# Slot tables of a routed feed-forward layer: made with slots on partitions and spread by TensorE, exponential of the choices on GpSimd, order of the stage between attention and the slots changed

### What is the reference?

```python
x = x + xattn(layernorm(x), ctx, pad_mask, sub_mask)       # 16 batches x 128 tokens, D = 256, 16 heads
xf = layernorm(x)                                          # 2048 x 256
ys = geglu(xf @ Ws1 + bs1) @ Ws2 + bs2                     # shared, hidden 512
top_val, top_idx = top_k((xf @ Wr + br) / TAU, 2)          # router, 12 experts
top_w = softmax(top_val)
for each expert e of a token:                              # hidden 768
    yr += top_w[e] * (geglu(xf @ We1[e] + be1[e]) @ We2[e] + be2[e])
x = x + ys + yr
```

### What was edited?

The tables are no longer made as 43 columns alike on all partitions (128x473 elements a step), but with the slot number on the partition (128x33 at most, three columns as the result). TensorE multiplies each column, repeated over 128 columns, by an identity, which puts the three rows of 43 numbers on all partitions, in PSUM, and VectorE makes the tables from there. The exponential of the choices moves from ScalarE to GpSimd, as a power of e. In the stage between attention and the slots, products of group 0 stand ahead of the last pair's router steps on TensorE; gates and subtractions of group 0 ahead of the last layer norm, and that ahead of the row numbers, on VectorE; the last reciprocal root ahead of one more scattered tile on GpSimd; and `x_lo(0)` ahead of the rows of the output on VectorE.

```diff
@@ TensorE
+            def slot_rows():
+                pe.wait_ge(slots_ready, 1)
+                for j in range(3):
+                    last = pe_.matmul(ps_t[:, 1, j * SLOTS:(j + 1) * SLOTS], slot_col[:, j:j + 1].broadcast_to([P, P]),
+                                      const[:, C_ID:C_ID + SLOTS], start=True, stop=True)
+                last.then_inc(rows_spread, 1)
...
-            pe.wait_ge(xb_free, PAIR_STEPS_END)
-            router("r", PAIRS - 1, PAIR_STEPS_END, 1)
             pe.wait_ge(normed, B)
             chunk_down(0, 0, SH)
             chunk_down(0, 1, SH)
+            pe.wait_ge(xb_free, PAIR_STEPS_END)
+            router("r", PAIRS - 1, PAIR_STEPS_END, 1)
+            chunk_down(0, 2, SH)
             router("l", PAIRS - 1, PAIR_STEPS_END + 1, 1, PAIR_STEPS_END + 1)
-            chunk_down(0, 2, SH)
...
                 chunk_down(g, 2, SH)
+                if g == RANKS_IN:
+                    slot_rows()
@@ ScalarE
+            hidden_high(0, 2)
             router("r", PAIR_STEPS_END, 1)
-            hidden_high(0, 2)
...
-                else:
-                    sc.wait_ge(gap_ready, 1)
-                    act.activation(ex[:, :], ex[:, :], ACT.Exp).then_inc(ex_ready, 1)
@@ VectorE
-            def slot_experts():
-            def slot_places():
-            def slot_starts():
-            def tile_tables():
+            def slot_columns():
                 vec.tensor_copy(tab_cum[:, :], cum_e[:, :])
+                part = const[:, C_PART:C_PART + 1]
+                chain(vec.tensor_scalar(past[:, 0, :], cum_e[:, 0:E - 1], part, None, ALU.is_le))
+                vec.tensor_tensor(past[:, 1, :], past[:, 0, :], const[:, C_STEP:C_STEP + E - 1], ALU.mult)
+                chain(vec.tensor_tensor(past[:, 2, :], past[:, 0, :], tiles_e[:, 0:E - 1], ALU.mult))
+                chain(vec.tensor_reduce(slot_col[:, :], past[:, :, :], AX.X, ALU.add))
+                chain(vec.scalar_tensor_tensor(slot_f[:, :], slot_col[:, 2:3], -1.0, part, ALU.mult, ALU.add))
+                vec.scalar_tensor_tensor(slot_col[:, 2:3], slot_col[:, 0:1], float(REGION // P), slot_f[:, :],
+                                         ALU.mult, ALU.add).then_inc(slots_ready, 1)
...
+            def slot_tables():
+                ve.wait_ge(rows_spread, 1)
+                expert, place, row = (ps_t[:, 1, j * SLOTS:(j + 1) * SLOTS] for j in range(3))
+                vec.tensor_scalar(tab_row[:, :], row, float(P), None, ALU.mult)
+                vec.tensor_copy(tab_ring[:, :], place)
+                vec.tensor_scalar(tab_need[:, :], expert, 2.0, None, ALU.add)
+                vec.tensor_scalar(sel_ind[:, :], expert, const[0:P, C_ROW:C_ROW + 1], None,
+                                  ALU.is_equal).then_inc(tables_ready, 1)
...
-            ve.wait_ge(xb_free, LAST_R + 3)
-            row_numbers(1)
             hidden_low(0, 0)
-            ln2_apply(PAIRS - 1)
             hidden_low(0, 1)
             chunk_gate(0, 2)
             chunk_gate(0, 3)
+            ln2_apply(PAIRS - 1)
+            ve.wait_ge(xb_free, LAST_R + 3)
+            row_numbers(1)
...
             hidden_low(1, 2)
+            tile_counts()
+            slot_columns()
             x_group_lo(2)
             chunk_gate(1, 3)
-            tile_counts()
             hidden_low(1, 3)
...
             hidden_low(2, 0)
-            slot_experts()
+            slot_tables()
             chunk_gate(2, 1)
             hidden_low(2, 1)
-            slot_places()
-            slot_starts()
             chunk_gate(2, 2)
             hidden_low(2, 2)
-            tile_tables()
             chunk_gate(2, 3)
             hidden_low(2, 3)
+            x_lo(0)
             out_places()
             out_rows(0)
             out_rows(1)
-            x_lo(0)
@@ GpSimd
-            for t in range(3, 7):
+            for t in range(3, 6):
                 scatter(t)
             rstd(ln2_var, ln2_rs, mv2, ve2, rs2, PAIRS - 1, pstep2)
-            scatter(7)
+            for t in range(6, 8):
+                scatter(t)
...
             first_w2()
+            gp.wait_ge(gap_ready, 1)
+            pool.tensor_tensor(ex[:, :], euler[:, :], ex[:, :], ALU.pow).then_inc(ex_ready, 1)
             gp.wait_ge(tables_ready, 1)
             gp.wait_ge(out_rows_ready, 1)
             expert(1)
```

More of the change, by code:

```diff
@@ L15 @@
+import math
 import concourse.bass as bass
@@ L44 @@
 C_RANK = C_ROW + 1
-C_SLOT = C_RANK + E
-C_STEP = C_SLOT + SLOTS
+C_PART = C_RANK + E
+C_STEP = C_PART + 1
 C_REGION = C_STEP + E - 1
@@ L193, in build @@
     best = put("best", [P, TILES], f32, ub)
-    slot_e = put("slot_e", [P, SLOTS], f32, ub)
-    slot_r = put("slot_r", [P, SLOTS], f32, ub)
-    slot_f = put("slot_f", [P, SLOTS], f32, ub)
+    slot_col = put("slot_col", [P, 3], f32, ub)
+    slot_f = put("slot_f", [P, 1], f32, ub)
+    base_e = put("base_e", [P, E], f32, ub)
+    euler = put("euler", [P, TILES], f32, ub)
     rden = put("rden", [P, H], f32, ub)
@@ L216, in build @@
     ones_e = put("ones_e", [P, E], f32, rt)
-    be = [offset_of["slot_r"]]
-    base_e = put("base_e", [P, E], f32, be)
     assert rt[0] <= offset_of["mask_b"]
     rt = [offset_of["mask_b"]]
-    past = put("past", [P, SLOTS, E - 1], f32, rt)
-    past2 = put("past2", [P, SLOTS, E - 1], f32, rt)
+    past = put("past", [P, 3, E - 1], f32, rt)
     assert rt[0] <= offset_of["up_bias"] + 2 * 2 * HR * 4
@@ L272, in build @@
     out_rows_ready = sem("out_rows_ready")
+    slots_ready, rows_spread = sem("slots_ready"), sem("rows_spread")
     xt_ready, xt_hi, xt_lo = map(sem, ("xt_ready", "xt_hi", "xt_lo"))
@@ L1244, in _ @@
             vec.memset(eps[:, :], EPS).then_inc(setup_ready, 1)
+            vec.memset(euler[:, :], math.e)
             vec.memset(y_row[:, :], 0.0).then_inc(zero_ready, 1)
@@ L1531, in _ @@
             each_pair(ve, pair)
-            wide = [P, SLOTS, E - 1]
-            def over_tiles(a):
-                return a.rearrange("p (o e) -> p o e", o=1).broadcast_to(wide)
             LAST = len(BATCHES) - 1
@@ L1580, in slot_places @@
-            def slot_places():
-                chain(vec.tensor_tensor(past2[:, :, :], past[:, :, :], over_tiles(const[:, C_STEP:C_STEP + E - 1]), ALU.mult))
-                chain(vec.tensor_reduce(slot_r[:, :], past2[:, :, :], AX.X, ALU.add))
-            def slot_starts():
-                chain(vec.tensor_tensor(past2[:, :, :], past[:, :, :], over_tiles(tiles_e[:, 0:E - 1]), ALU.mult))
-                chain(vec.tensor_reduce(slot_f[:, :], past2[:, :, :], AX.X, ALU.add))
-            def tile_tables():
[L1592 to L1597, removed]
+                part = const[:, C_PART:C_PART + 1]
@@ L1600, in tile_tables @@
                                                ALU.mult, ALU.subtract))
-                vec.tensor_scalar(tab_need[:, :], slot_e[:, :], 2.0, None, ALU.add)
-                vec.tensor_scalar(sel_ind[:, :], slot_e[0:P, :], const[0:P, C_ROW:C_ROW + 1], None,
+            def slot_tables():
[5 more added lines that the diff above has]
+                vec.tensor_scalar(sel_ind[:, :], expert, const[0:P, C_ROW:C_ROW + 1], None,
                                   ALU.is_equal).then_inc(tables_ready, 1)
@@ L2090 @@
     c[:, C_RANK:C_RANK + E] = E - np.arange(E)
-    c[:, C_SLOT:C_SLOT + SLOTS] = np.arange(SLOTS)
+    c[:, C_PART] = np.arange(P)
     c[:, C_REGION:C_REGION + E] = np.arange(E) * REGION
```

### Where does the old version spend its time?

The page is one execution under the profiler, slowest core; times in us unless marked ns, Lnnn a source line. Parts: engine busy times, 40 slices in busy tenths (PEclk is TensorE's granted clock), DMA queues, the critical chain, the costliest instruction groups (busy, mean ns, idle before and its releaser), DMA issues.

```text
span 613.2 us, 14080 instructions
## 1 busy us (share of the span) xinstructions
PE 565.7 (92%) x4092; PEld 474.4 (77%) x4093; DVE 438.5 (72%) x977; ACT 283.4 (46%) x629; POOL 365.7 (60%) x419
## 2 busy tenths in 40 slices
PE   6889999999887949999999999999999999999995
PEld 5767787777676947788878888788887888889994
DVE  5779888889786675666666666666666666664777
ACT  3456667666562333344444444444444444444331
POOL 4252555420587759998929875798792980001773
PEclk8989999999797968999999999999999999999998
DMA  9951576849224422574442652545643421101443
GB/s 288 386 226 64 196 259 251 310 160 383 99 87 172 145 87 90 212 241 150 145 170 100 225 184 99 180 138 196 197 157 110 155 75 34 34 18 36 138 141 117
DMA packets 47619, 98.91 MB, mean 161 GB/s; under 512 B 4448, under 2 KB 23520, under 8 KB 47584
## 3 DMA queue, kind: packets, MB, share of 16 engines
q1 hardware_dynamic: 36192, 50.41, 23.3%
q0 software_dynamic: 10976, 47.72, 23.1%
q10 hardware_dynamic: 416, 0.33, 0.2%
HBM read 57.15 MB, written 39.19 MB: 157 GB/s over the span
## 4 chain that ended last, share of the span: by engine, by line
PE 73%; DVE 12%; POOL 5%; issue 5%; ACT 2%; DMA 1%; DVEq 0%; SPq 0%; ACTq 0%; POOLq 0%
PE ps_s L801 30%; PE ps_o L834 10%; PE ps_s L763 5%; PE ps_o L835 5%; PE ps_t L811 3%; DVE prob L1337 3%; DVE nmax L1330 2%; POOL rows_in L1935 2%; PE ps_t L596 2%; PE ps_s L579 2%; PE ps_s L585 2%; PE ps_s L811 1%; PE ps_x L822 1%; PE ps_x L521 1%; POOL ring L1832 1%
## 5 line engine op out<-in xcount | busy, mean ns | idle before, releaser
L801 PE MATMUL ps_s<-ring,xTh 128*128 (+1 forms) x516 | 153.2, 419 | 0.5 <-DVE xTl L1656 0.5
L801 PEld LDWEIGHTS ps_s<-ring,xTh 128*128 128x128 f32 x516 | 89.1, 190 | 15.9 <-issue 0.9
L1642 DVE TENSOR_TENSOR ag<-ps_s,up_bias 128x512 f32<-128x512 f32 x129 | 88.8, 688 | 13.0 <-PE ps_s L801 10.2
L834 PE MATMUL ps_o<-ring,hTh 128*128 x258 | 96.1, 410 | 0.9 <-DVE hTl L1651 0.9
L1832 POOL TENSOR_TENSOR ring<-stage,ring 128x512 fp32r<-128x512 f32 x76 | 95.5, 1290 | 1.1
L801 PE MATMUL ps_s<-ring,xTl 128*128 (+1 forms) x258 | 81.0, 395 | 0.0
L835 PE MATMUL ps_o<-ring,hTl 128*128 x258 | 72.2, 280 | 0.0
L2048 POOL DMA_INDIRECT gath<-rows_out,idx_out x32 | 31.0, 968 | 66.3 <-DMA rows_out<-y_row 56.8
L1117 ACT ACTIVATE ps_s<-ag 128x256 f32<-128x256 f32 x129 | 50.2, 389 | 38.9 <-DVE ag L1642 37.9
L1647 DVE TENSOR_TENSOR ag<-ag,ps_s 128x256 f32<-128x256 f32 x129 | 54.3, 421 | 16.1 <-ACT ps_s L1117 0.5
L1125 ACT ACTIVATE hTh<-ps_t 128x256 fp32r<-128x256 f32 x86 | 33.0, 384 | 55.5 <-PE ps_t L811 55.5
(11 more groups left out here) (271 smaller groups left out, 1216.0 us busy)
## 6 DMA issues: line engine op xcount, KB each, us to landing
rows_in<-y_row SPq DMA_DIRECT2D x8, 3328.0 KB, 12.0
stage<-in_w POOLq DMA_DIRECT2D x12, 1536.0 KB
stage<-in_w POOLq DMA_DIRECT2D x12, 768.0 KB, 5.4
up_bias<-in_bias POOLq DMA_DIRECT2D x12, 768.0 KB, 5.1
xrow<-rows_in SPq DMA_DIRECT2D x43, 128.0 KB, 2.1
rows_out<-y_row SPq DMA_DIRECT2D x43, 128.0 KB, 1.8
xn_all<-xn2p SPq DMA_DIRECT2D x8, 256.0 KB, 2.4
out<-x_all SPq DMA_DIRECT2D x16, 128.0 KB
```

Source lines behind the costliest of these rows:

```text
L801: last = pe_.matmul(ps_s[:, i, :], x[:, c, :], weights(place, off + c * 2 * HR + i * 2 * D, 2 * D), start=n == 0, stop=n == 5)
L834: pe_.matmul(ps_o[:, :], hTh[i][:, c, :], weights(place, a, 2 * D), start=i == 0 and c == 0, stop=False)
L1642: vec.tensor_tensor(ag[i][:, :, :].rearrange("p a n -> p (a n)"), ps_s[:, i, :], bias, ALU.add)\
```

### How long did it take before?

| what | value |
|---|---|
| time, median of 3 runs (lowest to highest) | 615.17 us (614.42 to 616.7) |
| profiled execution: time / span | 615.06 us / 613.2 us |
| busy share of the span | PE 92%, DVE 72%, POOL 60%, ACT 46% |
| PE, 200.00 to 216.50 us (groups 1 and 2) | busy 15.47 us of 16.50, granted clock 1.00 |
| PE, 216.50 to 229.56 us (end of group 2) | busy 5.16 us of 13.06, granted clock 0.61 |
| PE, 250 to 540 us (slots) | busy 286.08 us of 290.00, granted clock 1.00 |
| DVE, seven large table steps (L1574 to L1588), 213.97 to 221.22 us | 0.62, 0.64, 0.65, 1.74, 0.65, 0.92, 0.65 us, with a gate and a subtraction between them |
| DVE, final rows of the output (L1543 to L1551), 226.85 to 229.17 us | 0.35, 0.36, 0.35, 0.17, 0.36, 0.35, 0.17 us |
| GpSimd `rs` (L1820, power, 128x2) | 0.72 us |
| GpSimd idle before the weights of expert 1 (L1980 at 229.77 us) | 6.88 us |
| `xrow` load, issue to landing | 2.1 us |

### What happened to the run time?

Run time went down by 1.7%.

The changed kernel takes 604.35 us in the median (602.29 to 611.93), the kernel before, beside it, 615.28 us (612.45 to 616.7): a ratio of 0.9825, with a 95% interval of 0.9803 to 0.9847. The profiled execution took 602.79 us, with a span of 600.9 us.

The account below looks back on a forecast made before the run. The bound was taken as the VectorE and ScalarE chain before the slots, then the scatters, not TensorE there; slots 8.5 us sooner, less about 1 us for expert 1's weights, gave 607.5 us, range 603.5 to 611.5 us.

Parts of the forecast that it names:

- the first product of the slots: Slot 0, behind attention: its products start at about 221 instead of 229.56 us, 8.5 us sooner.
- The mechanism: Between attention and slots: waits run through VectorE's wide table steps and ScalarE's two table loads; TensorE waits 7.4 us for subtractions.
- The parts can't be added: Ahead of the first slot: it needs all scatters, issued nearly back to back, so the removed pieces can't all be had.
- The last layer norm: Before the slots: TensorE's 3.5 us wait mostly goes, the root coming about 2.5 us sooner and group 0 filling the gap.
- The load: Behind the last scatter: only GpSimd's 0.85 us wait for row numbers can go, moving it from 217.48 to about 218.8 us.
- Seven large table steps, 5.9 us: VectorE before the slots: seven wide steps leave the chain, most becoming columns of about 0.2 us each, placed earlier.
- About 1 us added by the columns ahead of the third group's subtraction (`x_group_lo(2)`): Before the slots: about 1 us is added to the chain ahead of `x_group_lo(2)`.
- The power on GpSimd inside its idle time: Before the slots: the added power fits inside GpSimd's 6.88 us of idle time.
- the strongest way to no gain: Slow power on 16 columns, expert 1's weights late, TensorE stalling for the whole gain: about 615.5 us; no separate chance given.
- the end of the sum: In the slots, TensorE 98.6% busy: nearly all 8.5 us reaches the end, less about 1 us for expert 1's weights.

### Why was the prediction right?

The forecast was 607.5 us, 603.5 to 611.5 us, with the first product of the slots 8.5 us sooner; the kernel took 604.35 us, and its first product came 9.15 us sooner. That is counted over the stage: from the start of GpSimd's reciprocal root for the last pair but one, which lies ahead of the change, to the first product of slot 0. What follows is called the rest. The mechanism held; the gain of the time, 10.9 us against 7.7 forecast, was under-sized, mostly behind the first product.

**Main cause.** The gain comes from taking the table steps, the exponential and the output rows out of the chain of VectorE and ScalarE that ended at the first slot. With all of these changed and only the old order put back the kernel took 604.0 us, against 604.35 us with the whole change and 615.28 us before. The tables carry much of it: with the old ones put back alone it took 610.36 us, and with the new tables alone 610.41 us. The exponential and the output rows, added together to those new tables in the old order, brought 610.41 to 604.0 us. The new order alone gave 610.65 us, but nothing beyond the noise once the rest was changed.

**The parts can't be added: right.** The forecast said that the removed pieces couldn't all be had, since the first slot needs all scatters. Alone, the order shortens the stage by 2.73 us, and the tables by 3.63 us; as the last part added, the order shortens it by 1.17, the exponential's move by 0.59 us. These are single profiles, and the same stage in two of them differed by 0.55 us, so the 0.59 us can't be told from nothing. The last layer norm came as forecast: its root started 2.35 us sooner behind the one before it (about 2.5 us forecast), and TensorE's 3.5 us wait for it went. After the change TensorE waits 1.52 us for the first slot's rows, whose load starts 2.12 us behind the last scatter's end; before, the load had been issued 6.7 us ahead of its use. The load was forecast 0.85 us sooner, by a wait of GpSimd ahead of the last scatters; counted from the same root it came 1.02 us sooner (40.53 against 41.55 us). The size is luck: that wait is gone, but the last scatter starts only 0.22 us sooner (37.44 against 37.66 us). The other 0.80 us lie between its end and the load, a stretch of 2.92 us before and 2.12 after, and of 1.49 to 1.51 us in the six other profiled kernels, and why it differs isn't shown.

**Seven large table steps, 5.9 us: right in size as they stood, but partly another thing.** Six of them have 128x473 elements; the first is a copy of 128x12, which took 0.62 us there and 0.17 us in the run with the old tables put back. One of the six had taken 1.74 us; the same step took 0.65 us in that run, where it didn't meet GpSimd's subtractions of weights. There, however, three steps of 43 elements took 1.28, 1.19 and 1.17 us beside those subtractions, against 0.20, 0.20 and 0.19 us before. The Trainium skill, "SBUF — State Buffer", section "SBUF: two separate sides", says that VectorE and GpSimd share one pair of ports, which a GpSimd instruction or a VectorE one with two SBUF inputs (or in a two-port mode) holds from start to end while the other waits. By it such a step can cost up to one GpSimd instruction more, and the trace agrees: 1.28 us beside subtractions of 1.3 us each, while a reduction with one input (128x473) took 0.65 us beside such subtractions as by itself. The new table steps that come last read PSUM and took 0.19 to 0.26 us, at a time when no subtraction ran on GpSimd.

**About 1 us added by the columns ahead of the third group's subtraction (`x_group_lo(2)`): wrong.** The columns ran from 201.74 to 203.23 us, and VectorE then still waited 0.93 us for ScalarE. So they delayed nothing there. TensorE's six short products for the spreading took 0.76 us.

**The power on GpSimd inside its idle time: half right, and without cost.** It took 3.14 us for 128x16, and the weights of expert 1 began 222.65 us into the span, 2.2 us after the output rows were done; so it isn't wholly inside idle time. But the strongest way to no gain, that TensorE then stalls for weights, didn't come. The profile puts a wait of 0.90 us at 301.5 us down to the weights of expert 4; the kernel before waits 0.86 us at the same place, with its weights done in time, and so does the kernel with the exponential back on ScalarE, without the power (0.87 us, 605.0 us in all).

**The step that was mis-sized: the end of the sum.** The forecast took 1 us off behind the first product, for the weights of expert 1. No run shows such a loss, and the rest is 0.99 us shorter instead. About half of that is TensorE's clock: its granted clock over slot 0 was 0.87 after and 0.75 before, behind a shorter stretch of waiting, and the 5.91 us from slot 0's first product to the next slot's transposes became 5.00 us; at the transposes after those 0.51 us of the 0.91 are left. The forecast had the clock of the waiting stretch before it (0.61) and put no price on it. Stage and rest together make 10.1 of the 10.9 us of the medians; the other 0.8 us can't be told from the varying start of the kernel, where the profiled pair differs by 2.16 us and a kernel that differs from the changed one by padding alone was 2.6 us later than it, at the same median.

What stays open: what the output rows' move behind `x_lo(0)` gives by itself wasn't tried, nor what fewer scatters would give; and where the other half of the 0.99 us comes from.

### What carries over to other kernels?

When several steps on a chain are removed at once, look for what comes next behind it (here the load behind the last scatter) and sum up to that point, not beyond: the order, which gave 2.7 us of the stage alone, was worth 1.2 us as the last part added. A small computation whose result is alike on all partitions can be laid along the partitions and spread by a matrix product: its steps fall from 0.65 to about 0.2 us. Price the clock of the stretch behind a removed wait too: it was worth 0.5 to 0.9 us here. And before a wait is put down to the change, look for it in the kernel before: the 0.90 us that the profile gives to late weights stood there already, as 0.86 us.

### What did the runs show of the hardware?

- The same VectorE instruction, 128x43 with both operands in SBUF, took 0.20 us by itself and 1.28 us beside GpSimd's subtractions of 1.3 us each. A reduction of 128x473, one operand, took 0.65 us either way.
- GpSimd's power took 0.72 us for 128x2 and 3.14 us for 128x16; ScalarE's exponential of the same 128x16 took 0.22 us, with a table load of 1.28 us on either side of it.
- At the start of the kernel TensorE's eight products behind the first keys took 2.61 us in the profiled execution before and 1.89 us after, and the granted clock between 12 and 20 us was 0.83 and 1.00. Before the first transposes it had waited 3.84 and 2.96 us; but two kernels that waited 2.74 and 2.98 us also ran at 0.72 from 9 to 15 us, so the length of this wait alone doesn't decide it.
- TensorE waits 0.80 to 0.90 us each of three times that its loop over ten slots comes round, in all eight profiled kernels.
